# Token mixer with experts: expert units as two halves placed by a budget, one maximum piece to a slot

### What does this kernel compute?

```python
xn = _layernorm(x)
# attention: heads of 16, causal
scores = einsum('bhqd,bhkd->bhqk', q, k) / sqrt(16)
attn = softmax(where(causal, scores, -inf)); o = einsum('bhqk,bhkd->bhqd', attn, v) @ Wo + bo
# experts, on xn as 4096 tokens
topk_w, topk_idx = top_k(softmax(xn @ gate_w.T), 4)      # weights normalised to sum 1
y = sum_e combine[:, e] * ((silu(xn @ w_gate[e]) * (xn @ w_up[e])) @ w_down[e])
y = y + (silu(xn @ sw_gate) * (xn @ sw_up)) @ sw_down
return x + o + y
```

### What was edited?

Each unit is cut into a first half (row transposes of the next unit, gate and up, the products) and a second half (transpose of `hf`, high and low part, down matmuls of the unit before). A fixed table of costs spreads the halves over the 320 slots less four; a second half follows its first by two units and stands ahead of the slot's maximum and score pieces where a first half is in the same slot. `hf` gets a third buffer. Maximum pieces stand one to a slot in slots 0 to 17, ahead of the score piece; the maxima are transposed in slot 18 rather than 17, into `smp`. The expert number is read at the end of the slot, a unit earlier than before. Masks go row half by row half in turn, and one of each pair covers 64 columns. Projections stand in every second slot from slot 8 of the next batch row. GpSimd's and the DMA queue's lists follow the new order.

```diff
-        hf = sb("hf", [P, 2, I])
+        FB = 3
+        hf = sb("hf", [P, FB, I])
         h16 = sb("h16", [IP, 2, 2, 2, P], F16)
         YB = 4
...
         outs = ps("outs", [P, 2, D])
-        mxp = gup[0:4 * KT, 3 * P:4 * P]
+        mxp = smp[0:4 * KT, 0, 0:P]
         xp = turn[:, 0:2 * P].bitcast(F16)
         hp = turn[0:IP, 2 * P:4 * P]
...
         NV = SU + UT
-        B0U = SU // HG
-        BU = UT // (NG - HG)
-        RT = HG * BU
-        MAX_SLOTS = [1, 2, 3, 4, 4, 5, 6, 7, 8, 9, 9, 10, 11, 12, 13, 14, 15, 16]
-        TURN, FINISH, RECIPS, OUT0 = 17, 6, 3, 6
-        PROJECT_AT = {(0, 9): 0, (0, 11): 1, (0, 13): 2, (0, 15): 3, (0, 17): 4, (0, 19): 5, (1, 1): 6, (1, 3): 7}
-        HALF_AFTER = (8, 13)
+        TURN, FINISH, RECIPS, OUT0 = 18, 6, 3, 6
+        PROJECT_FROM = 8
 
         def max_pieces():
...
             return [st for st in range(NST) if LAST[st] + 1 == n]
 
...
-        def unit_at(g, n):
-
-            at = AT_16 if g < HG else AT_12
-            if n not in at:
-                return None
-            return (g * B0U if g < HG else SU + (g - HG) * BU) + at.index(n)
+        def project_at(g, n):
+
+            k = g % HG * SLOTS + n - PROJECT_FROM
+            return k // 2 if g >= HG and k >= 0 and k % 2 == 0 and k // 2 < KT else None
+
+        def fixed_work(g, n):
+
+            st, pairs = SCP[n]
+            w = CH - STEPS[st][2]
+            work = 100 + len(pairs) * (w * 5 // 12 + (100 if w < CH or STEPS[st][1] == 4 * STEPS[st][0] else 0))
+            work += 330 if n < TURN and g + 1 < NG else 0
+            work += sum(200 + w * 7 // 6 for w in (CH - STEPS[x][2] for x in values_at(n)))
+            return work + (1750 if project_at(g, n) is not None else 0)
+
+        def spread_units():
+
+
+            halves = []
+            for v in range(NV + LAG):
+                halves += [(0, v)] * (v < NV) + [(1, v - LAG)] * (v >= LAG)
+            cost = [(880 if v < SU else 1200, 980)[h] for h, v in halves]
+            every = [(g, n) for g in range(NG) for n in range(SLOTS)]
+            per_slot = (sum(cost) + sum(fixed_work(g, n) for g, n in every)) / (len(every) - SPARE)
+            first, second, i, used = {}, {}, 0, 0
+            for k, x in enumerate(every):
+                used += fixed_work(*x)
+                for _ in range(2):
+                    if i < len(halves) and used + cost[i] / 2 <= per_slot * (k + 1) and x not in (first, second)[halves[i][0]]:
+                        (first, second)[halves[i][0]][x] = halves[i][1]
+                        used += cost[i]
+                        i += 1
+            assert i == len(halves)
+            return first, second
+
+        LAG, SPARE = 2, 4
+        FIRST, SECOND = spread_units()
+        second_slot = {v: g * SLOTS + n for (g, n), v in SECOND.items()}
...
 
         @block.tensor
         def _(pe):
-            def masks(bank, e, col, mask):
-                for a in range(2):
-                    last = pe.matmul(bank[:, col:col + P], s.idh[64 * e:64 * e + 64, a], mask[64 * e:64 * e + 64, a],
-                                     start=False, stop=a == 1, tile_position=(64 * e, 0), skip_group_check=True)
+            def masks(banks, col, mask, halves):
+
+                for a, begin, end in halves:
+                    for e in range(2):
+                        rows = slice(64 * e, 64 * e + 64)
+                        last = pe.matmul(banks[:, e, col + begin:col + end], s.idh[rows, a], mask[rows, a, begin:end],
+                                         start=False, stop=True, tile_position=(64 * e, 0), skip_group_check=True)
                 return last
 
...
+                    if g:
+                        pe.wait_ge(nm_done, g)
                 if reduced > 0:
                     pe.wait_ge(red_done, reduced)
...
                                          tile_position=(64 * e, 0), skip_group_check=True)
                 for t, k0, w, col in blocks:
                     if k0 + w == (t + 1) * P:
-                        for e in range(2):
-                            last = masks(banks[:, e], e, col + w - P, s.maskq)
+                        last = masks(banks, col + w - P, s.maskq, ((0, 0, P), (1, P // 2, P)))
                 last.then_inc(smax_done, 1)
...
-            def turn_max(g, units):
+            def turn_max(g):
 
                 pe.wait_ge(rmax_done, g + 1)
-                if units:
-                    pe.wait_ge(hf_done, units)
                 pe.transpose(mxp, rmax[:, g % 2, :], s.ident[:, :]).then_inc(mT_done, 1)
 
...
                     for i, j in enumerate(pairs):
-                        for e in range(2):
-                            last = masks(stp[:, e], e, i * w, s.maskk)
+                        last = masks(stp, i * w, s.maskk, ((1, 0, P), (0, 0, P // 2)))
                 last.then_inc(st_done, 1)
...
                 return t[(slice(None), bass.ds(e, 1)) + ix].rearrange("p o i -> p (o i)")
 
             experts = {}
+            turned_rows, turned_h = [0], [0]
 
             def turn_rows(r):
                 q = r % GB
                 pe.wait_ge(xg_in[q], 16 * (r // GB + 1))
-                pe.wait_ge(hl_done, SU + r - 2)
+                pe.wait_ge(hl_done, turned_h[0])
+                if turned_rows[0]:
+                    pe.wait_ge(xc_done, turned_rows[0])
                 for a in range(2):
                     for h in range(HC):
                         o = (a * HC + h) * P
                         last = pe.transpose(xp[:, o:o + P], XG[:, q, a, h], s.ident16[:, :])
                 last.then_inc(xp_done, 1)
+                turned_rows[0] += 1
+
+            def load_expert(r):
                 experts[r] = pe.value_load(s.tile_e[0:1, r:r + 1], min_val=0, max_val=E - 1)
 
             def expert_of(v):
...
-            def gate_up(v, maxima):
+            def gate_up(v):
                 if v:
                     pe.wait_ge(hf_done, v)
-                if maxima:
...
-                if v + 2 >= SU and v + 2 < NV:
-                    pe.wait_ge(xc_done, v + 2 - SU + 1)
+                if turned_rows[0]:
+                    pe.wait_ge(xc_done, turned_rows[0])
                 for c in range(2):
-                    last = pe.transpose(hp[:, c * P:(c + 1) * P], hf[:, v % 2, c * IP:(c + 1) * IP], s.ident[:, :])
+                    last = pe.transpose(hp[:, c * P:(c + 1) * P], hf[:, v % FB, c * IP:(c + 1) * IP], s.ident[:, :])
                 last.then_inc(hT_done, 1)
+                turned_h[0] += 1
 
             def down(v, projected):
...
             pe.wait_ge(red_done, MP)
             projected = 0
             youts = 0
             for g in range(NG):
-                b, hg = g // HG, g % HG
                 for n in range(SLOTS):
-                    pieces = [m for m in range(MP) if MAX_SLOTS[m] == n and g + 1 < NG]
-                    if pieces:
-                        max_piece(g + 1, pieces[0], smp, MP * (g + 1) + pieces[0])
+                    a, z = FIRST.get((g, n)), SECOND.get((g, n))
+
+                    def second_half():
+                        turn_h(z)
+                        if z:
+                            down(z - 1, projected)
+                        return z // SH if z <= SU else TT + z - SU
+
+                    if a is not None and z is not None:
+                        youts = second_half()
+                    if n < TURN and g + 1 < NG:
+                        max_piece(g + 1, n, smp, MP * (g + 1) + n)
                     score_piece(g, n)
-                    v = unit_at(g, n)
-                    if v is not None:
-                        if SU <= v + 1 < NV:
-                            turn_rows(v + 1 - SU)
-                        gate_up(v, min(g + 2, NG) if n > TURN else g + 1)
-                        if v >= 2:
-                            down(v - 2, projected if b else 0)
-                            youts = (v - 1) // SH if v - 2 < SU else TT + v - 1 - SU
-                        if v >= 1:
-                            turn_h(v - 1)
-                    for m in pieces[1:]:
-                        max_piece(g + 1, m, smp, MP * (g + 1) + m)
                     if n == TURN and g + 1 < NG:
-                        turn_max(g + 1, (unit_at(g, TURN - 1) or unit_at(g, TURN - 2)) + 1)
-                    if b and (hg, n) in PROJECT_AT:
-                        project(b - 1, PROJECT_AT[hg, n], youts)
+                        turn_max(g + 1)
+                    t = project_at(g, n)
+                    if t is not None:
+                        project(g // HG - 1, t, youts)
                         projected += 1
+                    if a is not None:
+                        if SU <= a + 1 < NV:
+                            turn_rows(a + 1 - SU)
+                        gate_up(a)
+                    elif z is not None:
+                        youts = second_half()
                     if n == 0 and g:
                         values(g - 1, NST - 1)
```

(146 more changed lines are left out.)

### What does the profiler show before the change?

One profiled execution on the slowest core, in us unless ns is written; L12 is line 12 of the kernel. 1 busy time (PEld: TensorE's weight loads), 2 busy tenths in 40 slices (PEclk: granted clock), 3 DMA queues, 4 the chain that ended last, 5 costly groups with the idle time before them and its releaser, 6 DMA issues.

```text
span 1341.9 us, 28356 instructions
## 1 busy us (share of the span) xinstructions
PE 1069.0 (80%) x9654; PEld 586.3 (44%) x9654; DVE 785.0 (59%) x1659; ACT 662.7 (49%) x1219; POOL 569.4 (42%) x524
## 2 busy tenths in 40 slices
PE   2788148989898888888888888787878798888885
PEld 1554114545454545444444444343434454444444
DVE  6888786586767653555555554546555545555321
ACT  4777104445454544455555544454546444555660
POOL 6333157777300033444444434344535334444541
PEclk9888659999899999899999999898989999898997
DMA  5888502232422224434243424343424334332433
GB/s 171 278 289 279 144 21 74 55 92 74 112 82 69 75 46 73 77 53 97 49 96 49 97 40 89 64 89 56 90 54 86 57 63 83 56 70 41 72 45 60
DMA packets 97476, 119.63 MB, mean 89 GB/s; under 512 B 25433, under 2 KB 81898, under 8 KB 97346
## 3 DMA queue, kind: packets, MB, share of 16 engines
q0 software_dynamic: 41056, 56.59, 23.6%
q1 hardware_dynamic: 56290, 61.27, 15.9%
HBM read 67.96 MB, written 49.30 MB: 87 GB/s over the span
## 4 chain that ended last, share of the span: by engine, by line
PE 57%; DVE 15%; issue 7%; ACT 3%; DMA 2%; SPq 1%; POOL 0%; ACTq 0%; POOLq 0%; DVEq 0%
PE gup L1130 17%; PE outs L1156 11%; DVE part L1220 10%; PE pvp L1074 7%; PE smp L1025 6%; PE stp L1054 4%; PE turn L1107 4%; PE outs L1081 3%; PE turn L1142 3%; DMA out<-Y,slots 2%; PE smp L1010 2%; PE stp L1010 2%; ACT probs L1350 2%; DVE oe L1241 1%; DVE h L1269 1%
## 5 line engine op out<-in xcount | busy, mean ns | idle before, releaser
L1350 ACT ACTIVATE probs<-stp 128x1024 f32<-128x1024 f32 (+1 forms) x320 | 300.4, 939 | 394.7 <-PE stp L1010 242.9
L900 POOL DMA_INDIRECT out<-Y,slots x144 | 228.2, 1585 | 536.0 <-ACT Y L1378 451.6
L1220 DVE TENSOR_REDUCE part<-smp 128x2 f32<-128x256 f32 (+2 forms) x372 | 346.6, 953 | 90.8 <-PE smp L1010 58.7
L1130 PE MATMUL gup<-gu_w,XC 128*128 (+1 forms) x1248 | 243.4, 333 | 49.4 <-issue 44.5
L1259 DVE SCALAR_TENSOR_TENSOR sg<-th,gup 128x176 f32<-128x176 f32 x208 | 70.2, 338 | 277.7 <-ACT th L1356 275.0
L1156 PE MATMUL outs<-dn_w,h 88*128 (+1 forms) x1248 | 202.2, 292 | 4.6 <-DVE h L1269 4.5
L1025 PE MATMUL smp<-Ks,Qs 48*128 48x128 f16 (+2 forms) x744 | 112.2, 340 | 95.5 <-DVE part L1220 83.7
L1130 PEld LDWEIGHTS gup<-gu_w,XC 128*128 128x128 f16 x1248 | 119.8, 100 | 139.9 <-issue 84.1
L1074 PE MATMUL pvp<-probs,Vs 128*32 128x512 f32 (+3 forms) x1536 | 166.0, 505 | 0.1
L894 POOL DMA_INDIRECT XG<-xrow_d,slots x144 | 144.7, 1005 | 45.9 <-issue 43.6
L1156 PEld LDWEIGHTS outs<-dn_w,h 88*128 88x128 f16 x1248 | 126.8, 102 | 70.8 <-issue 9.3
(11 more groups left out here) (167 smaller groups left out, 1063.4 us busy)
## 6 DMA issues: line engine op xcount, KB each, us to landing
rb<-rsum_d SPq DMA_DIRECT2D x64, 128.0 KB
Ks<-k_d SPq DMA_DIRECT2D x96, 64.0 KB
Qs<-q_d SPq DMA_DIRECT2D x96, 64.0 KB
v_d<-V SPq DMA_DIRECT2D x8, 544.0 KB, 4.2
Vs<-v_d SPq DMA_DIRECT2D x16, 272.0 KB, 3.5
X<-L_attn_x POOLq DMA_DIRECT2D x8, 512.0 KB, 5.4
xrow_d<-XR SPq DMA_DIRECT2D x8, 512.0 KB, 4.9
xcol_d<-XT SPq DMA_DIRECT2D x8, 512.0 KB, 5.0
```

The costliest lines, as they stand in the source:

```text
L900: pool.indirect_dma_start(s.out, bass.IndirectOffsetOnAxis(ap=slots[:, r, 0:1], axis=0), Y[:, r % YB], None, compute_op=ALU.add).then_inc( ...
L1130: last = pe.matmul(gup[:, 0:2 * I], XC[:, x % 2, a, h], weights_of(s.gu_w, e, b, h, slice(0, 2 * I)), start=n == 0, stop=n == 5)
L1220: last = dve.tensor_reduce(part[:, g % 2, k0 // CH, :, j, t], banks[:, :, col:col + w], AX.X, ALU.max)
L1350: act.activation(to, of, ACT.Exp, scale=float(DK) ** -0.5 / QS ** 2).then_inc(exp_done, 1)
```

### What were the times without the change?

| | before |
|---|---|
| median of 3 runs (range), us | 1342.28 (1338.03 to 1344.15) |
| profiled execution, its own time, us | 1343.47 |
| its span, us | 1341.9 |
| TensorE busy, us (share) | 1069.0 (80%) |
| VectorE, ScalarE, GpSimd busy, us | 785.0, 662.7, 569.4 |
| mean granted TensorE clock | 0.925 |

### What did the forecast say?

The prediction took TensorE to set the pace from 240 to 1240 us, busy 849.81 of 1000 us, with 150 us idle. Its terms, 55 + 25 + 15 - 20 = 75 us, gave 1267 us, likely between 1225 and 1305.

### Did it help?

| | before | after |
|---|---|---|
| median, us (10 runs each) | 1341.68 | 1281.53 |
| profiled execution, its own time, us | 1343.47 | 1288.45 |
| its span, us | 1341.9 | 1286.8 |
| TensorE busy, us | 1069.0 | 1036.0 |
| mean granted TensorE clock | 0.925 | 0.919 |

The account below looks back on a forecast made before the run.

Parts of the forecast that it names:

- even maximum pieces: TensorE's 75.9 us wait for VectorE's reductions before score-maximum pieces; one piece in each of 18 slots was to win back 55 us.
- the moved load: 39.6 us of TensorE idle before gate and up matmuls, read as the expert-number load; 25 us expected back.
- the masks: Masks busy 49.6 + 53.7 us; one of each two now covers 64 columns rather than 128: 15 us gained.
- a cost of 20: Allowance of 20 us for new costs: maxima turned one slot later, and row transposes soon after second halves.
- the maxima's later turn: Maxima turned one slot later, so their way through VectorE and transfer into the queries has less cover; within the 20 us.
- second halves in the way of the row transposes: Every second half is followed soon by row transposes that wait for its low part; within the 20 us.

### Why was the prediction right, and where its terms were wrong?

The prediction was 1267 us, from 1225 to 1305, at 0.91 for faster; 1281.5 us is inside. The direction and the reason, idle of TensorE that the change takes away, were right. The terms were not, and it is in part luck that they made up for one another. For even maximum pieces, the moved load and the masks the forecast was 55 + 25 + 15 = 95 us; the kernel before with these three alone took 1247.3 us, 94 us less, but the load gave far more of it and the pieces far less. Beyond that the halves gave some 40 us and the budget took some 74, where the forecast had a cost of 20.

**The main cause of the gain is the place of the expert-number load.** With that load alone moved to the end of the slot, the kernel before went from 1341.7 to 1257.5 us, 84 us, more than the whole change's 60. Put back alone in the changed kernel, it cost 36 us (1281.5 to 1317.8 us), since the wait for gathers shrank by 28 us in exchange. The prediction gave the load 25 us, of 39.6 us of idle put down to issue. This term was mis-sized, because it took the idle for the whole cost. The load itself takes about 0.3 us on TensorE's list. In a spot where nothing else held TensorE, a routed unit's gate and up matmuls started 0.75 us after the first row transpose with the load between, 0.36 us of it idle, and 0.24 us without it: the overlap with the last transposes is lost too. The six down matmuls right behind took 0.94 us rather than 0.82; why is not shown. By sums over the routed stage the load cost 0.52 us a unit, 75 us over 144 units.

The gate and up matmuls themselves were not slower: six took 1.07 and 1.06 us, and with 0.31 us for one that is 0.15 us from start to start, at a granted clock of 1.00 in both spots. The Trainium skill, page "TensorE: Matmul & The Clock Gate", section "Back-to-back issue gap", gives columns / 2.4 + 2.5 ns as the gap of one isolated matmul at the full clock, and says that with many columns this counts too much for a stream with weight loads; the estimate for 352 columns is 149 ns. The trace agrees with the formula itself, here in a stream with weight loads.

**The maximum pieces gave less than forecast by themselves.** The prediction took 55 us from even spacing. Spacing alone, in the kernel before, gave 17.5 us: the wait for reductions fell from 83.7 to 42.1 us, and the maxima's transfer, turned a slot later, cost 23.8 us more of waiting. In the changed kernel both are small (16.3 and 4.5 us). With whole units at even slots, even pieces, early loads and the new masks the two waits were 42.9 and 32.4 us; with halves at the same even slots 26.3 and 12.2 us. These two kernels are some 40 us apart (1247.3 and 1207.2 us). They differ in the halves and also in the slots of the projections, so most of what remained goes with the two together.

**The masks were about right.** The forecast was 15 us; their busy time over the span fell from 118.7 to 106.3 us (60.6 + 55.3 + 2.8 to 54.4 + 49.6 + 2.3). They were not run alone.

**The cost that decided the size was not in the sum.** The prediction allowed 20 us for the maxima's later turn and for second halves in the way of the row transposes; the trace shows 4.5 us for the first, as much as before, and no wait of row transposes for a low part. In their place stands a wait that the prediction didn't name: 94.7 us in which row transposes wait for gathers. A gather is issued by GpSimd behind the scatter-add of the unit six earlier, and a scatter-add waits for the one before to land. The chain of waits of the changed kernel around 820 us (start, us, what):

```profile
814.79 1.57 POOL out L931
...
816.66 2.77 DMA XG<-xrow_d,slots
...
819.48 0.40 PE turn L1142 x4
819.87 0.96 PE gup L1166 x6
...
822.94 0.47 ACT Y L1419
...
824.01 1.57 POOL out L931
```

It is a loop: a scatter-add, behind it the gather, the row transposes and matmuls that waited for it, the output that these matmuls held back in TensorE's order, and the scatter-add that waits for that output. The loop takes 9.2 us for two scatter-adds: they start at 814.79, 819.48 and 824.01 us. The order is in these lines of TensorE, and between the two scatter-adds stands this one of GpSimd:

```profile
819.48 0.40 PE L1142 MATMUL turn<-ident,XG 128*128 128x128 f16 x4 [0.63 <-DMA XG<-xrow_d,slots]
...
821.90 0.82 PE L1193 MATMUL outs<-dn_w,h 88*128 x6
```

```profile
819.48 1.58 POOL L931 DMA_INDIRECT out<-Y,slots  x1 [1.81 <-ACT Y L1419]
```

Where a unit's row transposes stand ahead of the down matmuls of the unit four before it, as here those of unit 66 stand ahead of those of unit 62, the loop holds two scatter-adds; where they stand behind them, it holds three. The kernel before, and the halves at the old even slots, have three for every unit. The budget, which counts TensorE's costs and not this order, leaves two for 104 of the 144 routed units. Sorted so, the trace of the changed kernel has 88.9 of the 94.7 us of gather wait at those 104 (0.85 us each) and 5.8 us at the other 40 (0.15 us each).

The budget also bunches units: groups with most of the projections hold 8 or 9, most others 13 or 14, where 12 stood before. The waits do not follow that. From 530 us on the changed kernel has 19, 20, 14, 20, 18 and 15 scatter-adds in stretches of 100 us, and 14.5, 13.9, 11.3, 17.0, 9.7 and 10.2 us of gather wait in them; the halves at even slots have 21 and 20 in their first two such stretches and 0.7 and 3.1 us.

Two runs show that the late gathers are the loss. With the gathers issued eight units ahead, which adds two scatter-adds to the loop, the wait fell from 94.7 to 30.5 us and the time from 1281.5 to 1218.9 us. With the same halves at the old even slots the wait fell to 26.6 us and the time to 1207.2 us: the budget itself costs some 74 us.

What stays open: no run changed the order of row transposes and down matmuls alone, so that the order is the cause is read from the trace and the lists and not shown by an experiment; why the down matmuls right behind the load were slower; and the share of the granted clock (0.96 to 0.98 in the stage) in the gain of the moved load.

### What carries over to other kernels?

A register load in TensorE's list can cost more than the idle beside it (here 0.52 us a unit for a load of 0.3 us), since the work on its two sides no longer overlaps: move it to where the engine has other work before the value is used, and compare the start times around it and not the idle alone. When work is spread by a budget, follow every loop that runs through several engines' lists, above all through serial DMAs of GpSimd, and count how many units it holds in the new order; the costs of the busiest engine alone do not show it. Before a wait is counted as won, ask which list will be the next to be late; here gathers issued two units earlier, for which the buffers were already there, were worth 63 us.

### What did the runs show of the hardware?

The load of one number into a TensorE register has a median of 302 ns, and cost 0.52 us a unit where the matmuls that need it came right after it.

In the changed kernel an indirect scatter-add of 128 KB took 3.8 us from issue to landing (median), a gather of the same size 2.9 us. The Trainium skill, page "DMA: Bandwidth & Descriptors", section "Anatomy of one DMA — SWDGE (gpsimd) path", fits 2.0 us plus bytes / 436,000 us for a DMA issued by GpSimd; the estimate for 128 KB is 2.3 us, less than both, and the measurements decide. Around 820 us of the changed kernel three scatter-adds, each of which waits for the one before to land, came 4.7 and 4.5 us apart.
